# Four-layer graph network: transposes of P, x1, x3 and the last state by VectorE blocks and a DRAM scratch instead of TensorE

### What does this kernel compute?

```python
x = layernorm(x + L0(x)); x = layernorm(x + L1(x)); x = layernorm(x + L2(x)); x = layernorm(x + L3(x))
# L0: h = x @ W; e = leaky_relu(s1[:, None] + s2[None, :]) * adj; att = softmax(e); elu(att @ h + beta * h)
# L1: q, k, v = x @ Wq.T, x @ Wk.T, x @ Wv.T; rel = adj.T * (q @ k.T); (rel / norm(rel, rows)) @ v
# L2: (D^-1/2 adj D^-1/2) @ (x @ weight) + bias
# L3, three times, h = x at first:
#     av = concat(adj @ h, adj @ h)
#     z = sigmoid(av @ w3.T + h @ u3.T + b); r = sigmoid(av @ w4.T + h @ u3.T + b)
#     hv = tanh(av @ w5.T + (r * h) @ u5.T + b); h = (1 - z) * h + z * hv
```

### What was edited?

From turn 1 on, P, x1 and x3 are no longer transposed by TensorE, and neither is the last h of turns 0 to 14. VectorE transposes the 32x32 blocks of the 128x512 tile in one instruction, with the blocks in the order of their target. SyncE writes the result to a DRAM scratch in one transfer, waits until it has landed, and reads it back into SBUF in four transfers, one for each group of 32 target partitions. All these transfers go in runs of 32 floats. P goes from E2 to E, x1 from SQ to rel, x3 from hv to hT, and the last h from keep to YO. The consumers read the regrouped tile in SBUF instead of the PSUM bank: the copy of x3's transpose out of PSUM is dropped from turn 1 on. Some pairs of semaphores are merged, and the orders of all five queues, the prologue included, are new; TensorE's loop loses the eight steps shown, of which only the removed lines are given.

```diff
+        def kept_in_dram(what):
+            return [nc.dram_tensor(f"{what}_kept{b}", [16, 32 * P], F32).ap() for b in range(BG)]
+        x3_kept, h_kept, x1_kept, p_kept = [kept_in_dram(what) for what in ("x3", "h", "x1", "p")]
+        Q = P // 32
+        SPREAD = 16
+        MOVES = SPREAD + 16 * Q
+        OUT_MOVES = MOVES + 16
+        def blocks_by_target(t):
+            return flat(t).rearrange("p (j a b n) -> p b a j n", j=Q, a=2, b=2)
+        def blocks(t):
+            return flat(t).rearrange("p (b a j n) -> p b a j n", j=Q, a=2, b=2)
 # SyncE
+            def spread(kept, src, moved):
+                to = kept.rearrange("c (r n) -> r c n", n=32)
+                sp.dma_start(to, flat(src).rearrange("r (c n) -> r c n", n=32)).then_inc(moved, 16)
+            def fetch(dst, kept, moved):
+                for j in range(Q):
+                    of = kept[4 * j:4 * j + 4, :].rearrange("c (q r n) -> r (c q) n", q=Q, n=32)
+                    to = flat(dst)[j * 32:j * 32 + 32, :].rearrange("r (c n) -> r c n", n=32)
+                    sp.dma_start(to, of).then_inc(moved, 16)
+            def x1_out(g, b):
+                sp.wait_ge(f[b]["x1_blocks"], g)
+                spread(x1_kept[b], SQ[b], f[b]["x1_moved"])
+            def x1_regroup(g, b):
+                sp.wait_ge(s["x1_moved"], MOVES * (g - 1) + SPREAD)
+                fetch(rel[b], x1_kept[b], s["x1_moved"])
...
 # VectorE
+            def x1_blocks(g, b):
+                dve.wait_ge(f[b]["x1_ready"], 2 * g + 2)
+                dve.wait_ge(f[b]["norm_ready"], 2 * g)
+                dve.wait_ge(f[b]["rel_hi"], g)
+                dve.wait_ge(f[b]["rel_lo"], g)
+                dve.transpose(blocks_by_target(SQ[b]), blocks(X1[b])).then_inc(f[b]["x1_blocks"], 1)
+            def p_blocks(g, b):
+                dve.wait_ge(s["p_ready"], 2 * g)
+                dve.transpose(blocks_by_target(E2[b]), blocks(E[b])).then_inc(s["p_ready"], 1)
+            def x3_blocks(g, b):
+                dve.wait_ge(f[b]["x3_ready"], 2 * g + 2)
+                dve.wait_ge(h[b]["h_new"], 3 * g)
+                dve.transpose(blocks_by_target(hv[b]), blocks(XH[b])).then_inc(h[b]["state_blocks"], 1)
+            def h_blocks(g, b):
+                dve.wait_ge(h[b]["h_new"], 3 * g + 3)
+                dve.transpose(blocks_by_target(keep[b]), blocks(hT[b])).then_inc(h[b]["state_blocks"], 1)
             def kept(g, b, t):
                 dve.wait_ge(h[b]["z_ready"], 2 * (3 * g + t + 1))
+                if t == 0:
+                    once(dve, h[b]["out_moved"], OUT_MOVES * g - 16)
             def residual3(g, b):
+                dve.wait_ge(f[b]["xr_copied"], 16 * g + 16)
+                if not (isinstance(g, int) and g == G - 1):
+                    dve.wait_ge(h[b]["out_moved"], OUT_MOVES * g + MOVES)
+                    dve.tensor_tensor(flat(YO[b]), flat(YO[b]), flat(XR[b]), ALU.add).then_inc(h[b]["yo_ready"], 1)
+                    return
 # ScalarE
             def x1T_hi(g, b):
...
+                act.wait_ge(s["x1_moved"], MOVES * g)
+                act.wait_ge(s["front_psum"], in_bank(g - 1, "out2"))
+                copy(flat(xT[b][0]), flat(rel[b])).then_inc(s["part_hi"], 1)
             def take_x3_hi(g, b):
...
+                act.wait_ge(h[b]["hT_moved"], MOVES * g + 1)
                 copy(flat(hTs[b][0]), flat(hT[b])).then_inc(h[b]["hT_hi"], 1)
 # TensorE, the loop
-                    at(1, x1_to_T, 0)
-                    at(3, h_to_N, 1, 2)
-                    at(2, x3_to_T, 1)
-                    at(1, l0_turn, 1)
-                    at(1, x1_to_T, 1)
-                    at(0, l0_turn, 0)
-                    at(2, h_to_N, 0, 2)
-                    at(1, x3_to_T, 0)
 # SyncE, the loop
+                at(0, load_x, 0); at(4, store, 1); at(1, x1_out, 0); at(1, x1_regroup, 0); at(2, x3_out, 1)
+                at(2, x3_regroup, 1); at(3, h_out, 1); at(0, load_x, 1); at(3, h_regroup, 1); at(1, x1_out, 1)
+                at(2, keep_x3, 1); at(0, p_out, 0); at(1, x1_regroup, 1); at(0, p_regroup, 0); at(2, keep_x3, 0)
+                at(1, x3_out, 0); at(3, store, 0); at(2, h_out, 0); at(1, x3_regroup, 0); at(2, h_regroup, 0)
+                at(0, p_out, 1); at(0, p_regroup, 1)
```

More of the change, by code:

```diff
@@ L197, in in_first @@
         def in_first(g, what):
-            return len(FIRST_BANK) * g + FIRST_BANK.index(what) + 1
+            if isinstance(g, int) and g == 0:
+                return FIRST_BANK.index(what) + 1
+            return (len(FIRST_BANK) - 1) * g + (FIRST_BANK.index(what) + 1 if what != "s2" else 2)
         def first_part(g, what):
@@ new lines, in x3_out, with x3_regroup, h_out, h_regroup @@
+            def x3_out(g, b):
+                sp.wait_ge(h[b]["state_blocks"], 2 * g)
+                spread(x3_kept[b], hv[b], h[b]["hT_moved"])
+            def x3_regroup(g, b):
+                sp.wait_ge(h[b]["hT_moved"], MOVES * (g - 1) + SPREAD + 1)
+                fetch(hT[b], x3_kept[b], h[b]["hT_moved"])
+            def h_out(g, b):
+                sp.wait_ge(h[b]["state_blocks"], 2 * g + 1)
+                spread(h_kept[b], keep[b], h[b]["out_moved"])
+            def h_regroup(g, b):
+                sp.wait_ge(h[b]["out_moved"], OUT_MOVES * g + SPREAD)
+                fetch(YO[b], h_kept[b], h[b]["out_moved"])
@@ L315, in merged @@
                 at(4, store, 1)
+                at(1, x1_out, 0)
+                at(1, x1_regroup, 0)
+                at(2, x3_out, 1)
+                at(2, x3_regroup, 1)
+                at(3, h_out, 1)
+                at(0, load_x, 1)
+                at(3, h_regroup, 1)
+                at(1, x1_out, 1)
                 at(2, keep_x3, 1)
+                at(0, p_out, 0)
+                at(1, x1_regroup, 1)
+                at(0, p_regroup, 0)
                 at(2, keep_x3, 0)
-                at(0, load_x, 1)
+                at(1, x3_out, 0)
                 at(3, store, 0)
-            def last_turns():
-                store(G - 4, 1); store(G - 3, 0); keep_x3(G - 2, 1); store(G - 3, 1); keep_x3(G - 2, 0)
-                keep_x3(G - 1, 0); store(G - 2, 0); store(G - 2, 1); keep_x3(G - 1, 1); store(G - 1, 0)
-                store(G - 1, 1)
+                at(2, h_out, 0)
+                at(1, x3_regroup, 0)
+                at(2, h_regroup, 0)
+                at(0, p_out, 1)
+                at(0, p_regroup, 1)
+            def last_turns():
+                x1_out(G - 1, 0); x1_regroup(G - 1, 0); store(G - 4, 1); keep_x3(G - 2, 0); x3_out(G - 2, 1)
+                h_out(G - 3, 1); x3_regroup(G - 2, 1); h_regroup(G - 3, 1); x1_out(G - 1, 1); x1_regroup(G - 1, 1)
+                h_out(G - 2, 0); x3_out(G - 1, 0); x3_regroup(G - 1, 0); store(G - 3, 0); h_regroup(G - 2, 0)
+                keep_x3(G - 2, 1); x3_out(G - 1, 1); keep_x3(G - 1, 0); store(G - 3, 1); h_out(G - 2, 1)
+                x3_regroup(G - 1, 1); h_regroup(G - 2, 1); keep_x3(G - 1, 1); store(G - 2, 0); store(G - 2, 1)
+                store(G - 1, 0); store(G - 1, 1)
             first_turns()
@@ L522, in aggregate @@
                 pe.wait_ge(h[b]["hN_lo"], 3 * g + t + 1)
-                pe.wait_ge(h[b]["hT_taken"], g + 1)
+                first(pe, g, h[b]["hT_moved"], 1)
+                if t == 0:
+                    once(pe, h[b]["hv_ready"], 6 * g)
                 product(pA[b], hN[b], adj, N).then_inc(h[b]["state_psum"], 1)
@@ L838, in l0_p_hi @@
             def l0_p_hi(g, b):
-                act.wait_ge(f[b]["first_psum"], in_first(g, "p"))
-                copy(flat(pt[b][0]), pG[b][:, :]).then_inc(f[b]["first_hi"], 1)
+                if isinstance(g, int) and g == 0:
+                    act.wait_ge(f[b]["first_psum"], in_first(g, "p"))
+                    copy(flat(pt[b][0]), pG[b][:, :]).then_inc(f[b]["first_hi"], 1)
+                    return
+                act.wait_ge(f[b]["p_moved"], MOVES * g)
+                copy(flat(pt[b][0]), flat(E[b])).then_inc(f[b]["first_hi"], 1)
             def l0_u_hi(g, b):
@@ L858, in x1T_hi @@
                 s = f[b]
-                act.wait_ge(s["front_psum"], in_bank(g, "xT1"))
-                copy(flat(xT[b][0]), pF[b][:, :]).then_inc(s["part_hi"], 1)
+                if isinstance(g, int) and g == 0:
+                    act.wait_ge(s["front_psum"], in_bank(g, "xT1"))
+                    copy(flat(xT[b][0]), pF[b][:, :]).then_inc(s["part_hi"], 1)
+                    return
+                act.wait_ge(s["x1_moved"], MOVES * g)
+                act.wait_ge(s["front_psum"], in_bank(g - 1, "out2"))
+                copy(flat(xT[b][0]), flat(rel[b])).then_inc(s["part_hi"], 1)
             def normalise(o, src, small, ready):
@@ L880, in norm2 @@
                 once(act, h[b]["hN_lo"], 3 * g - 2)
-                once(act, h[b]["state_psum"], 10 * g - 9)
+                if isinstance(g, int) and g == 1:
+                    act.wait_ge(h[b]["state_psum"], in_state(0, 0, "x3T"))
+                else:
```

(160 more changed lines are left out.)

797 lines of the change are left out of this document (383 added, 414 removed).

### What did one profiled run look like?

The page is one execution under the profiler, slowest core; times in us unless marked ns, Lnnn a source line. Parts: engine busy times, 40 slices in busy tenths (PEclk is TensorE's granted clock), DMA queues, the critical chain, the costliest instruction groups (busy, mean ns, idle before and its releaser), DMA issues.

```text
span 1279.3 us, 29428 instructions
## 1 busy us (share of the span) xinstructions
PE 1242.5 (97%) x10515; PEld 1232.9 (96%) x10515; DVE 1032.0 (81%) x2469; ACT 894.1 (70%) x2027; POOL 413.8 (32%) x714
## 2 busy tenths in 40 slices
PE   4899999999999999999999999999999999999996
PEld 4799999999999999999999999999999999999996
DVE  6888888767888888888888888888888888877864
ACT  4776777667767677676776777677677777776654
POOL 1342323322342333425223342423334232333310
PEclk9999999999999999999999999999999999999998
DMA  5000010000100010000000000000010000000001
GB/s 148 18 26 18 1 34 9 26 17 18 34 17 16 16 33 16 16 23 26 16 16 19 31 16 16 16 33 16 16 33 16 16 16 33 25 0 18 34 2 34
DMA packets 27141, 30.09 MB, mean 24 GB/s; under 512 B 3280, under 2 KB 22224, under 8 KB 27088
## 3 DMA queue, kind: packets, MB, share of 16 engines
q1 hardware_dynamic: 27088, 29.37, 7.0%
HBM read 12.59 MB, written 8.39 MB: 16 GB/s over the span
## 4 chain that ended last, share of the span: by engine, by line
PE 91%; DVE 4%; ACT 3%; issue 1%; DMA 0%; POOL 0%; SPq 0%; ACTq 0%; DVEq 0%; POOLq 0%
PE gates L345 21%; PE relation L345 19%; PE aggregate L345 17%; PE gates L533 7%; PE aggregate L562 7%; PE attention L345 6%; PE aggregate L364 4%; PE aggregate L569 3%; PE gates L540 3%; PE relation L364 2%; PE attention L364 1%; PE attention L435 1%; DMA arow<-in_L_gnn_a_dram 0%; DVE E L1273 0%; DVE hv L1402 0%
## 5 line engine op out<-in xcount | busy, mean ns | idle before, releaser
L345 PE MATMUL gates<-aT_hi,w_hi 128*128 128x256 f32 x768 | 218.3, 284 | 0.3
L345 PE MATMUL gates<-aT_lo,w_hi 128*128 128x256 f32 x768 | 214.5, 279 | 0.0
L345 PE MATMUL gates<-aT_hi,w_lo 128*128 128x256 f32 x768 | 214.3, 279 | 0.0
L1641 POOL TENSOR_TENSOR ln<-mv,minus_one 128x2 f32<-128x2 f32 x128 | 43.1, 336 | 431.8 <-DVE mv L1245 431.8
L345 PEld LDWEIGHTS gates<-aT_hi,w_hi 128*128 128x128 f32 x768 | 144.4, 188 | 1.7 <-issue 1.1
L345 PEld LDWEIGHTS gates<-aT_lo,w_hi 128*128 128x128 f32 x768 | 144.4, 188 | 0.0
L345 PEld LDWEIGHTS gates<-aT_hi,w_lo 128*128 128x128 f32 x768 | 144.3, 188 | 0.0
L942 ACT ACTIVATE tr<-gates,br 128x256 f32<-128x256 f32 x192 | 81.2, 479 | 75.8 <-PE gates L345 75.7
L864 ACT ACTIVATE X<-Y,ln 128x256 f32<-128x256 f32 x128 | 69.9, 596 | 59.3 <-POOL ln L1646 59.0
L345 PE MATMUL aggregate<-aT_hi,w_hi 128*128 128x256 f32 x384 | 109.9, 286 | 0.0
L1632 POOL TENSOR_TENSOR hN_lo<-XH,hN_hi 128x512 fp32r<-128x512 f32 x32 | 45.5, 1423 | 191.5 <-ACT hN_hi L793 191.5
(11 more groups left out here) (201 smaller groups left out, 4626.1 us busy)
## 6 DMA issues: line engine op xcount, KB each, us to landing
X<-in_x_dram SPq DMA_DIRECT2D x32, 256.0 KB, 2.9
XR<-XH SPq DMA_DIRECT2D x32, 256.0 KB, 2.3
out_dram<-YO SPq DMA_DIRECT2D x32, 256.0 KB, 2.8
tz<-in_L_gnn_w_w_dram SPq DMA_DIRECT2D x1, 512.0 KB, 6.9
tr<-in_L_gnn_w_w_dram SPq DMA_DIRECT2D x1, 512.0 KB, 7.6
rh<-in_L_gnn_w_w_dram SPq DMA_DIRECT2D x1, 512.0 KB, 7.8
hv<-in_L_gnn_W_dram SPq DMA_DIRECT2D x1, 256.0 KB, 2.9
arow<-in_L_gnn_a_dram SPq DMA_DIRECT2D x2, 128.0 KB, 4.6
```

What stands on the lines that cost most here:

```text
L345: mm = pe.matmul(o, l, r, start=start and j == 0, stop=stop and j == len(terms) - 1, skip_group_check=True)
L1641: pool.tensor_tensor(small[:, 2, :], means[:, :, 0], minus_one[:, :], ALU.mult).then_inc(ready, 1)
```

### What were the times without the change?

| | |
|---|---|
| time, median of 3 runs | 1282.05 us (1280.25 to 1282.16) |
| profiled execution, its span | 1279.3 us |
| TensorE matmul busy | 1242.5 us, 97% |
| VectorE busy | 1032.0 us, 81% |
| ScalarE busy | 894.1 us, 70% |
| GpSimd busy | 413.8 us, 32% |
| DMA queue of SyncE | 27088 packets, 29.37 MB, 7.0% of 16 engines |
| chain of waits that ended last | TensorE 91%, VectorE 4%, ScalarE 3% |

### Faster or slower?

The edit saved 1.5% of the run time.

| | before | after |
|---|---|---|
| time, median | 1281.15 us (1279.95 to 1282.16, 4 runs) | 1262.94 us (1261.35 to 1263.71, 4 runs) |
| ratio of the times | | 0.9854, 95% interval 0.9841 to 0.9867 |
| profiled execution, its span | 1279.3 us | 1259.5 us |
| TensorE busy, matmuls | 1242.5 us, x10515 | 1204.4 us, x10043 |
| VectorE busy | 1032.0 us, 81% | 1103.2 us, 88% |

The kernel got 18 us faster, where 42 had been forecast. A turn is the distance from one transpose of `s` (layer 0, b = 0) to the next in the trace.

The account below looks back on a forecast made before the run. The prediction took TensorE to bound the steady turns: 1282 us, less 53 of removed transposes, plus 11 of new waits, gives 1240 us, between 1218 and 1295.

Parts of the forecast that it names:

- The work removed: TensorE, all stages: 120 groups of four transposes at 0.44 us leave, 53 us, all on the path that sets the end.
- VectorE's added load: VectorE, each turn: block transposes at 0.68 us add 5.4 us, giving 72.6 us in a turn of 76.5, or 95%.
- some 10 us of new TensorE waits: TensorE: with almost no slack left on VectorE, about 10 us of new waits were expected.
- a few us: Prologue and tail: waits for a write's landing in one in-order queue may add a few us.
- The transfers: DMA queue: 14 ns a packet, 8 to 9 us a round trip, some 30 us of DMA time a turn, which fits.
- The feared 50 ns for a write: DRAM writes at 50 ns a packet: round trips take 102 us a turn, kernel 1600 us; slower overall had chance 0.19.

### Why the forecast of 1240 us was too low

The main cause of the measured outcome: the change took 52 us of work off TensorE, and 32 us came back as TensorE's lost time (13 in the prologue, 13 in the loop, 6 in the tail), so the kernel got only 18 us faster, 1281.2 to 1262.9 us. The largest single share of the 32 is a collision between VectorE and GpSimd, which the kernel before had too, but where it cost next to nothing. GpSimd's 128x512 passes stretch VectorE's instructions beside them by 0.3 to 1.1 us, from 0.43 to 1.51 us in one case. With those passes narrowed to 32 columns the changed kernel took 1242.2 us instead of 1262.9, 21 us less, and TensorE's lost time fell by 19 us in the trace; the kernel before took 1279.5 instead of 1280.9, 1.4 us less.

- **The work removed: right.** The forecast took 120 groups of four transposes at 0.44 us, 53 us. By the records TensorE's work fell from 1227 to 1175 us. The turn of the loop shows it too: 76.3 us before, 73.0 us with narrow passes, 3.3 us less where 8 groups at 0.44 give 3.5. But the forecast counted the prologue and the tail like the loop. In nine steady turns 32 us of work were removed and the time fell by 18 us; outside them 21 us were removed, and the time fell by 1.4 us.
- **VectorE's added load: the size nearly right, the conclusion wrong.** A block transpose was estimated at 0.68 us and took 0.71. The forecast saw VectorE at 95% and expected the waits from too little slack; it was 91% (72.81 of 80 us). It had taken 80 us for a turn that was 76.3: it added 5.4 us to the 67.16 of an 80 us stretch and divided by 76.5. Cutting 4 us of VectorE work from each turn by transposing 32 columns only brought the turn from 74.3 to 74.0 us. Narrowing GpSimd's passes left VectorE at 71.20 of 80 us, 1.6 us less than with wide passes, and brought the turn to 73.0. Here it mattered more which instruction was late than how full the engine was. That the forecast's 10 us of waits lie near the 13 that the loop lost is luck: the cause was another.
- **The step that failed: "some 10 us of new TensorE waits" and "a few us" for prologue and tail.** That term was 11 us in the sum and measured 32: 13 in the loop, 13 in the prologue, 6 in the tail. The 10 us were argued from VectorE's load in the steady turns. That leaves 1 us of the sum for the prologue and the tail, which lost 19, and there lies the largest part of the miss. For the loop, the rows that show the collision stood in the profile before: a mean of 822 ns for the `hT<-keep,hv` group and 790 ns for `rhs_lo`, beside 681 ns for a pass of the same shape. Three instructions a turn were stretched, 2.7 us a turn in all, with TensorE busy through it. The forecast counted this time as VectorE's work and didn't ask which result it would make late.
- **The 13 us of the loop: settled but for 2.** In the changed kernel one stretched mask step sits four VectorE instructions ahead of `rhs_lo`, and TensorE waits for `rhs_lo` in each turn; a stretched state update sits ahead of `hTs_hi`, the other wait. Without the stretching both waits are gone and the loop's lost time falls from 15.4 to 3.7 us, where the kernel before lost 2.1. The stretching itself didn't grow (2.7 us a turn before, 2.4 after). What changed is the lead of the results behind it, the time that a result lies ready before TensorE starts on it: without the stretching that `rhs_lo` leads its matmul by only 0.21 us and that `hTs_hi` by 0.57, while the `rhs_lo` that was hit in the kernel before leads by 2.17 us, and ScalarE took up the `hT` hit there 7.5 us after it was ready. Moving two steps in the orders, with the stretching kept, brought some 4 us (1259.0 us). How much of the small leads is the order and how much the removed TensorE work wasn't told apart.
- **Mechanism of the collision.** The traces show it where VectorE's instruction reads two SBUF tensors and a GpSimd 128x512 pass is under way; passes that read PSUM beside one kept their 0.7 us, and so did the few block transposes that fell beside one. The Trainium skill, "SBUF — State Buffer", section "SBUF: two separate sides", says that VectorE and GpSimd share a pair of ports as an exclusive lock for the whole instruction, also for VectorE operations with two SBUF inputs against a GpSimd operation that reads SBUF. These traces agree: 1.51 us for an instruction of 0.43 that started 0.15 us after a GpSimd pass of 1.37.
- **The transfers: right in the main.** A packet was put at 14 ns and took 15; the queue's share was 39%. The feared 50 ns for a write didn't come. A round trip in the tail took 9.7 us for 8 to 9 forecast. With plain copies instead of all round trips the kernel took 1261.6 us, no difference clear of noise, and the loop's turn stayed within 0.1 us. The landing waits in SyncE's queue cost the loop nothing.
- **The tail: partly settled.** It lost 6 us more than before. With narrow passes, short blocks and plain copies together it lost 8.3 us for 13.0 with narrow passes alone, so 5 of the 6 are the load and the round trips. The few us that the forecast feared from the waits for landing are among them, but it put 1 us for them and the prologue together. Putting the last x3 back on TensorE alone changed nothing (1262.5 us).
- **The prologue: open in part.** Of its 13 us, passes narrowed from turn 1 on brought back 6 (39.1 to 33.2). Whether that is the collision or GpSimd's results coming sooner wasn't told apart there: ScalarE waited 6.9 us for such results in the prologue, and 5.2 with narrow passes. The other 7 stay with passes, load and round trips all out of the way. They lie in the first 100 us, where TensorE did 537 matmuls and transposes in the changed kernel for 582 before, and most of them between 50 and 75 us: 3.5 us were lost there before, 8.7 after, and 7.5 with passes, load and round trips all out of the way. That stretch has new orders and eight more filler products. In two stretches of 3.4 us TensorE's granted clock was at its lower level, 1.2 GHz, shortly after waits of 2.3 and 2.1 us; neither lies between 50 and 75 us. With short block transposes and plain copies it stayed at 2.4 GHz from 21 us on, and the prologue still lost 36.9 us, where it lost 38.2 with short transposes alone and two such stretches of 6.8 us. That leaves the order as the likely reason, and it wasn't tried by itself.

### What carries over to other kernels?

Before counting on an engine's slack, compare the mean of each group with its shape's usual time: here the groups at 790 and 822 ns among others at 681 were those with a collision. It costs nothing as long as the late result still leads the instruction that takes it: 1.19 us of lead were left before, and 0.21 us of lead against 1.08 us of stretching weren't enough after. So look up, for each stretched instruction, how long its result lies ready before it is used, and again in the new order. And count the removed work only over the stages that the engine bounds: outside the nine steady turns 21 us of removed work gave 1.4 us here.

### What did the runs show of the hardware that had not been expected?

- A transfer of 256 KB in 2,048 runs of 128 bytes from SBUF to DRAM landed in 3.2 to 4.5 us, beside 2.3 for a plain copy in SBUF before the change and 3.1 after; at 15 ns a packet, 528208 packets filled 39% of the engines' time and didn't slow the loop.
- VectorE's 32x32 block transpose of 128x512 float32 with a permuted output took 0.67 to 0.71 us, as much as any 128x512 pass of it, and 0.2 us for 32 columns. In the loop none of them fell beside a 128x512 pass of GpSimd; outside it one that lay wholly beside such a pass took 0.70 us.
- One GpSimd pass of 1.3 to 1.8 us beside a VectorE instruction with two SBUF inputs added 0.3 to 1.1 us to it, and the profile counts that time as VectorE's busy time: with narrow passes the kernel before had VectorE busy for 64.68 us of 80 instead of 67.16.
